# Third norm's first four sums moved to GpSimd, with its places, the weight casts around it and the first O waits

## The chip, the cores and the metric

The kernel runs as one program on the 8 cores of one Trainium2 chip (two dies, cores 0 to 3 and 4 to 7). Each core works on its own inputs and none waits for another. The metric is the device time in microseconds of the slowest core. The median before the change is 1034.12 us of 3 runs (1031.01 to 1035.41).

## The reference

Two transformer layers with a layer norm behind each block, x of shape (4, 4096, 1024). Cut to what is computed:

```python
x = layernorm(x + softmax_causal(x Wq (x Wk)^T / sqrt(128)) (x Wv) Wo)       # first norm
x = layernorm(x + x + top2_gated_lora(x))                                    # second norm
# retention: A[t, s] = (Q K^T)[t, s] * 0.99^(t-s) for t >= s, else 0
x = layernorm(x + reshape(transpose(A (x W_V))))                             # third norm
x = layernorm(x + (silu(x Wg^T / 127) * (x Wu^T / 127)) Wd^T / 127)          # fourth norm
```

The transpose and reshape in the retention mean that one row of its output, as the third norm takes it, holds values of one feature over time. So it is written to DRAM (`od`) feature by feature and read back row by row, and the rows of the second norm's result that belong to it are gathered from DRAM (`x2d`) by index.

## The kernel before

Core 2b + h works on batch b. Attention and retention are computed for all 4096 rows, in eight windows of 512 rows; the FFN for the core's half, 2048 rows, in four passes of 512.

**The order of work** is written out by hand. A counter p (the "place") runs from 0 to NP - 1, and each engine's program walks through all places and issues, at each, what tables assign to it: steps of causal attention (`steps_at`), projections, the output product `wo`, the LoRA (`mid`, `bs`), and the groups of the retention (`r_groups`). Window n of the retention takes 28 places: sixteen with Q groups on the even ones (query times a merged weight, 8 products) and T groups on the odd ones (update of the running state by the window before, 4 products), then four V groups, four A groups (scores inside the window) and four O groups (output). NP - 28 is the first Q group of the last window, NP - 12 its first V group, NP - 4 its first O group. An O group has products with the state (`state_part`, 8 each, none in window 0) and four products of V and A.

**Queues.** Every engine runs its own instructions in order; waits on semaphores block what is behind them. Groups write to PSUM banks of a ring (`r_ring`), six banks in the last windows and three in the first ones. ScalarE empties Q and V banks (L791, L795) and copies the state (L870), VectorE empties T, A and O banks (L977, L962, L969). A group of TensorE waits until the bank, used some groups earlier, is empty. L668, L675, L682 are the Q, V and A products, L631 the state's, L696 the O, L701 the T products.

**The third norm**, first four tiles of 128 rows (f = 0 to 3), falls into the last window at the places `LN3`, relative to NP. `ln3_sum(f)` on VectorE waits for the tile of `od` (`o_ld`) and for the gathered tile (`g_ld`), adds the two bf16 tiles into an fp32 buffer `yb` (two of these, so tile 2 waits until tile 0 is normalised), and takes statistics of it (L947); every second tile it aggregates them. One place later `ln3_act` on ScalarE waits for these (L774, then L777 for the reciprocal root), for VectorE's bias, and writes two normalised tiles (L926), after which SyncE stores each to DRAM (L1366) and transposes it by DMA (L1372). The FFN's first product waits for all four transpositions.

**GpSimd** sums exponentials in the first attention (L1324) and issues, in order, the weight casts (int32 in DRAM to bf16 in SBUF, L1240), one per FFN block h of 128 hidden units, and the gathers (L1255). Blocks 0 to 4 are asked for near 290 us; blocks 5 to 10 when the last `wo` product and the first norm's last loaded transposition are done; then four gathers as soon as the last window's rows are in DRAM; then blocks 11 to 18; blocks 19 and up wait for the transpositions of x3. In the FFN, L751 are the gate and up products (16 per block), L764 the down products.

Of the kernel before, what the change touches and what calls it, by code (L numbers as in the profile page):

```python
# [24 lines left out]
NW = T // 512  # L25
# [22 lines left out]
LN2 = (-15, -9)  # L48
LN3 = (-26, -26, -23, -16)
LN3_0 = tuple(NP + i for i in LN3)  # L50
# [17 lines left out]
ME_V = (0, 1, 1, 1, 1, 1, 1, 0, 1, 1, 0, 0, 0, 0, 1, 1)  # L68
SPLIT = (1,)


# [177 lines left out]
def build_F():  # L249
# [22 lines left out]
    with contextlib.ExitStack() as st_:  # L272
# [169 lines left out]
        def pe_prog(t):  # L442
# [199 lines left out]
            def group(key):  # L642
# [41 lines left out]
                elif kind == "O":  # L684
# [4 lines left out]
                    if n and c < 3:  # L689
                        r_ring.wait_free(t, ("O", n, c + 1))  # L690
                        new_bank(("O", n, c + 1))
                        state_part(n, c + 1)
                    if c == 0:
                        r_ring.wait_emptied(t, *[(kd, n, i) for kd in "VA" for i in range(4)])
                    for i in range(4):
                        mm = t.matmul(bank[:, 128 * i:512], Vp[i][:, 128 * c:128 * (c + 1)],  # L696
                                      AT[i][:, 128 * i:512], start=(n == 0 and i == 0), stop=(i == 3))
# [71 lines left out]
        def act_prog(s):  # L769
# [73 lines left out]
            for p in range(NP):  # L843
# [56 lines left out]
                for i in range(2):  # L900
                    if p == LN3_0[2 * i + 1] + 1:
                        ln3_act(s, rstd, 0, i)

            for q in range(4):
                if q:
                    ln4_act(s, rstd, 4 * q - 1)
                for h in range(NH + 3):
# [6 lines left out]
                    for i in range(2):  # L914
                        if q < 3 and h == LN3_H[q][i] + 2:
                            ln3_act(s, rstd, q + 1, i)
                for j in range(3):
                    ln4_act(s, rstd, 4 * q + j)
            ln4_act(s, rstd, 15)

        def ln3_act(s, rstd, q, p):
            c = 2 * q + p + 1
            rstd(rs2[:], mv2[:, :, 1], ln3_mv, c, ln3_rs)
            s.wait_ge(ln3_nb, c)
            for i in range(2):
                s.activation(o_tile(4 * q + 2 * p + i), yb[i], AF.Identity, scale=rs2[:, i:i + 1],  # L926
                             bias=nb2[:, i:i + 1]).then_inc(x3_sb, 1)

# [15 lines left out]
        def dve_prog(v):  # L944
# [139 lines left out]
            def ln3_sum(f):  # L1084
                q, i = f // 4, f % 2
                v.wait_ge(o_ld[f % 4], 16 * (q + 1))
                v.wait_ge(g_ld[f % 4], 16 * (q + 1))
                if f < 2:
                    v.wait_ge(x2_sb, 32)
                elif f % 4 < 2:  # L1090
                    v.wait_ge(x3_sb, 4 * q)
                    if q >= 2:
                        v.wait_ge(y_st[i], 16 * (2 * q - 2))
                else:
                    v.wait_ge(x3_sb, f - 1)
                v.tensor_tensor(yb[i], o_tile(f), res_tile(f), OP.add).then_inc(y3_sb, 1)  # L1096
                v.wait_ge(y3_sb, f + 1)
                stats(yb[i], st2[:, i, :], bn3)
                if i:
                    v.wait_ge(bn3, 2 * f + 2)  # L1100
                    v.bn_aggr(mv2[:, 0, :], st2[:, 0, :])
                    v.bn_aggr(mv2[:, 1, :], st2[:, 1, :]).then_inc(ln3_mv, 1)
# [134 lines left out]

        def pool_prog(g):
            def cast(dst, src, done):
                g.dma_start(out=dst, in_=src).then_inc(done, 16)  # L1240
# [51 lines left out]
            for p in range(NP):  # L1292
# [17 lines left out]
                for k, j in steps_at(p):  # L1310
# [10 lines left out]
                    else:  # L1321
                        g.wait_ge(acc_sb, n - first_step(NSUM))
                        a = acc[k % 2][:, q0:512]
                        g.tensor_tensor(a, a, pr[:, q0:512], OP.add).then_inc(acc_sb, 1)  # L1324
            for h in range(5, 21):
                if h == 5:
                    m_ring.wait_filled(g, ("wo", 7, 3, 1))
                    g.wait_ge(x1T_ld, 448)
                if h == 12:
                    g.wait_ge(x1_sb, 32)  # L1330
                if h == 11:
                    g.wait_ge(x2T_ld, 512)
                    for f in range(4):
                        gather(f)
                if h == 16:
                    m_ring.wait_emptied(g, ("bs", 7, 3, 0), ("bs", 7, 3, 1))
# [187 lines left out]
```

## Time and profile before

| | |
|---|---|
| median of 3 runs | 1034.12 us |
| the profiled execution | 1034.32 us |
| its span on the slowest core (5) | 1032.7 us |
| spans of the eight cores | 1027.1 to 1032.7 us |
| TensorE busy (matmul) | 1006.0 us, 97% |
| VectorE, ScalarE, GpSimd busy | 43%, 39%, 14% |
| DMA engines, mean traffic | 105 GB/s |
| share of TensorE in the chain that ended last | 93% |

Columns of the views. A timeline row has start and duration in us, the engine, the line, the operation, out<-in with shape and type, the count, and in brackets the idle time of the engine ahead of it and who ended it; a row may merge several instructions. A row of the windows view has the stretch and its length, then for PE (TensorE), PEld (its weight loads), DVE (VectorE), ACT (ScalarE) and POOL (GpSimd) the busy us with the count of instructions, then the granted TensorE clock (1.00 is 2.4 GHz), the DMA engines' busy share and GB/s. "DMA to landing" is the time from the issue of a transfer to its completion. A group row ends in busy us and mean ns of one, then idle time ahead.

### The profile page before, as it was taken

To read this page: it belongs to the slowest core of one execution; us is meant where nothing else is said; L and a number is where in the kernel's file an instruction comes from. 1 tells how busy PE (TensorE), PEld (TensorE's weight loads), DVE (VectorE), ACT (ScalarE), POOL (GpSimd) and SP (SyncE) were. 2 spreads that over 40 slices of the span, in tenths; PEclk is the share of its full clock that TensorE was granted. 3 is DMA by queue.
4 is the path that set the end of the run, shared out by engine and by line. 5 is a ranking of instruction groups with operands and counts; after the bars stand their busy time and mean duration, and the time that the engine had idled before them with its cause. 6 is when DMAs were issued, how large, how long until landed. Compare 5 with 4: busy or idle time off the path is not lost.

```text
span 1032.7 us, 16146 instructions; the slowest of 8 cores (1027.1 to 1032.7 us)
## 1 busy us (share of the span) xinstructions
PE 1006.0 (97%) x5331; PEld 486.1 (47%) x5331; DVE 439.7 (43%) x815; ACT 404.3 (39%) x654; POOL 141.4 (14%) x158
## 2 busy tenths in 40 slices
PE   5999999999999999999899999999999999999997
PEld 4655444454554444445344444444444444444443
DVE  2243747565647474844521334243232333222123
ACT  3577546555546564542511312233022313121111
POOL 3123601323123431013020100000000000000000
PEclk9999999999999999999999999999999999999999
DMA  9999655455594535389999683232022201210002
GB/s 172 156 147 206 120 122 123 123 94 130 106 202 95 133 88 138 93 148 183 187 182 175 102 147 113 82 82 62 1 82 62 72 11 41 82 42 1 1 31 71
DMA packets 124687, 108.55 MB, mean 105 GB/s; under 512 B 83776, under 2 KB 100288, under 8 KB 124608
## 3 DMA queue, kind: packets, MB, share of 16 engines
q1 hardware_dynamic: 102816, 69.04, 27.7%
q0 software_dynamic: 21648, 38.29, 23.8%
q8 instruction: 46, 0.75, 0.3%
q14 instruction: 33, 0.27, 0.1%
q10 hardware_dynamic: 144, 0.20, 0.1%
HBM read 95.46 MB, written 25.17 MB: 117 GB/s over the span
## 4 chain that ended last, share of the span: by engine, by line
PE 93%; DMA 2%; DVE 2%; issue 1%; ACT 1%; SPq 0%; POOL 0%; DVEq 0%; ACTq 0%; POOLq 0%
PE pb L751 32%; PE pb L764 16%; PE pb L668 10%; PE pb L675 5%; PE pb L701 4%; PE pb L631 4%; PE pb L526 3%; PE pb L682 3%; PE pb L541 3%; PE pb L658 3%; PE pb L464 2%; PE pb L626 1%; PE pb L616 1%; PE pb L696 1%; PE pb L568 1%; PE pb L469 1%
## 5 line engine op out<-in xcount | busy, mean ns | idle before, releaser
L751 PE MATMUL pb<-arena 128*128 128x512 bf16 x1536 | 332.2, 379 | 0.0
L751 PEld LDWEIGHTS pb<-arena 128*128 128x128 bf16 x1536 | 150.3, 98 | 181.0
L764 PE MATMUL pb<-arena 128*128 128x512 bf16 (+2 forms) x792 | 166.5, 373 | 0.0
L1227 DVE SCALAR_TENSOR_TENSOR arena<-pb,arena 128x512 bf16<-128x512 f32 x96 | 65.9, 691 | 222.3 <-PE pb L751 187.2
L913 ACT ACTIVATE arena<-pb 128x512 bf16<-128x512 f32 x96 | 56.5, 597 | 216.2 <-PE pb L751 216.1
L668 PE MATMUL pb<-arena 128*128 128x512 bf16 x512 | 121.3, 381 | 2.3 <-ACT arena L791 2.3
L764 PEld LDWEIGHTS pb<-arena 128*128 128x128 bf16 x792 | 76.6, 98 | 89.6
L1324 POOL TENSOR_TENSOR arena<-arena 128x512 f32<-128x512 f32 (+3 forms) x81 | 89.2, 1101 | 152.9 <-ACT arena L856 149.6
L947 DVE BATCH_NORM_STATS2 st<-arena 128x6 f32<-128x512 f32 x160 | 102.9, 685 | 10.3 <-DVE arena L1068 2.5
L856 ACT ACTIVATE arena<-pb 128x512 bf16<-128x512 f32 (+2 forms) x144 | 78.8, 559 | 32.1 <-PE pb L526 20.1
L668 PEld LDWEIGHTS pb<-arena 128*128 128x128 bf16 x512 | 49.9, 98 | 61.7 <-issue 4.4
L791 ACT ACTIVATE arena<-pb 128x512 bf16<-128x512 f32 x64 | 38.1, 596 | 82.9 <-PE pb L668 82.9
L774 ACT ACTIVATE rs<-mv,epsc 128x2 f32<-128x2 f32 (+3 forms) x49 | 14.4, 294 | 131.7 <-DVE mv L1125 92.3
L1255 POOL DMA_INDIRECT arena<-x2d,gidx_s x16 | 15.5, 969 | 336.3 <-DVE arena L1096 266.8
L1118 DVE SCALAR_TENSOR_TENSOR arena<-pb,arena 128x512 f32<-128x512 f32 (+2 forms) x33 | 22.3, 675 | 89.8 <-PE pb L764 86.7
L675 PE MATMUL pb<-arena 128*128 128x512 bf16 x256 | 60.0, 379 | 0.0
L701 PE MATMUL pb<-arena 128*128 128x512 bf16 x224 | 58.4, 384 | 1.2 <-DVE arena L977 1.2
L977 DVE SCALAR_TENSOR_TENSOR arena<-arena,pb 128x512 f32<-128x512 f32 x48 | 32.8, 685 | 59.2 <-PE pb L701 58.6
L526 PE MATMUL pb<-arena 128*128 128x512 bf16 (+2 forms) x144 | 51.8, 360 | 3.6 <-ACT arena L856 2.8
L1068 DVE SCALAR_TENSOR_TENSOR arena<-arena,pb 128x512 f32<-128x512 bf16 x64 | 42.1, 681 | 30.0 <-PE pb L626 29.0
L1050 DVE SCALAR_TENSOR_TENSOR arena<-pb,rinv,arena 128x512 f32<-128x512 f32 x64 | 47.2, 740 | 13.3 <-PE pb L568 13.1
L541 PE MATMUL pb<-arena 128*128 128x512 bf16 (+2 forms) x144 | 51.8, 361 | 1.1 <-DVE arena L1188 0.9
(148 smaller groups left out, 915.3 us busy)
## 6 DMA issues: line engine op xcount, KB each, us to landing
arena<-x SPq DMA_DIRECT2D x7, 2048.0 KB, 10.2
arena<-wgu POOLq DMA_DIRECT2D x23, 512.0 KB, 16.1
x2d<-arena SPq DMA_DIRECT2D x32, 256.0 KB, 2.7
y<-arena SPq DMA_DIRECT2D x15, 512.0 KB, 2.9
arena<-xT POOLq DMA_DIRECT2D x6, 1024.0 KB, 26.1
arena<-wdT POOLq DMA_DIRECT2D x3, 2048.0 KB, 35.1
od<-arena SPq DMA_DIRECT2D x32, 128.0 KB, 2.4
arena<-od SPq DMA_DIRECT2D x16, 256.0 KB, 6.3
```

Source lines behind the costliest of these rows:

```text
L526: mm = t.matmul(pb[n % 2][:, q0:512], KT[:, 128 * j:128 * (j + 1)], QT[k % 2][:, q0:512], start=True, stop=not diag)
L541: mm = t.matmul(pb[2][:, q0:512], V0[:, 128 * j:128 * (j + 1)], pt[n % 4][:, q0:512], start=(j == 0), stop=(j == 4 * k + 3))
L668: mm = t.matmul(bank[:], M_s[:, ch, 128 * m:128 * (m + 1)], x2T[n % 2][:, ch, :], start=(ch == 0), stop=(ch == 7))
L675: mm = t.matmul(bank[:], x2T[n % 2][:, ch, 128 * i:128 * (i + 1)], wv1_s[:, ch, :], start=(ch == 0), stop=(ch == 7))
L701: mm = t.matmul(bank[:], x2[n % 2][i][:, 128 * m:128 * (m + 1)], Vp[i], start=(i == 0), stop=(i == 3))
L751: mm = t.matmul(bank[:], wsb[:, ch, :], x3T[q % 2][:, ch, :], start=(ch == 0), stop=(ch == 7))
L764: mm = t.matmul(pb[b][:, 0:hi - lo], hs[h][:, 128 * j:128 * (j + 1)], wd_blk[h // 8][:, h % 8, lo:hi], start=(h == 0), stop=(h == NH - 1))
L856: s.activation(pt[n % 4][:, q0:512], pb[n % 2][:, q0:512], AF.Exp, scale=SCALE_QK).then_inc(ex_sb, 1)
L913: s.activation(hs[h], pb[2 * (h % 4)][:], AF.Silu, scale=INV127).then_inc(gs_sb, 1)
L947: v.bn_stats(dst[:, 6 * h:6 * (h + 1)], src[:, 512 * h:512 * (h + 1)]).then_inc(seen, 1)
L1227: v.scalar_tensor_tensor(hs[h], pb[2 * (h % 4) + 1][:], INV127, hs[h], OP.mult, OP.mult).then_inc(hs_sb, 1)
L1324: g.tensor_tensor(a, a, pr[:, q0:512], OP.add).then_inc(acc_sb, 1)
```

## The change

- `LN3` is moved: the statistics of the first four tiles go from NP-26, -26, -23, -16 to NP-23, -22, -18, -13. ScalarE's root and tiles stood one place behind the second sum of a pair, both tiles at once (NP-25, NP-15); now root and first tile stand there (NP-21, NP-12), the second tile one place later.
- The sums of these four tiles are made by GpSimd, behind the four gathers; VectorE takes only their statistics.
- The four gathers and four sums stand ahead of block 15 instead of block 11.
- Blocks 5 to 8 are asked for when the first attention's last product is done; the wait that stood ahead of block 5 stands ahead of block 9.
- In an O group with c = 0, the wait for all V and A banks ahead of the four products becomes a wait per product for the V and A bank that it reads.
- Sums of the later passes stay on VectorE; ScalarE's part is only split into two functions.

```diff
--- before.py
+++ after.py
@@ -46,7 +46,7 @@
 MID = -21
 BS = (-20, -20, -18, -17, -12, -12, -11, -10)
 LN2 = (-15, -9)
-LN3 = (-26, -26, -23, -16)
+LN3 = (-23, -22, -18, -13)
 LN3_0 = tuple(NP + i for i in LN3)
 LN3_H = ((14, 22), (4, 14), (7, 19))
 WO_0 = (27, 29, 32, 37, 39, 41, 49, 55)
@@ -67,6 +67,7 @@
 XE_V = (0, 0, 1, 1, 1, 1, 0, 0, 1, 0, 0, 0, 1, 0, 0, 1)
 ME_V = (0, 1, 1, 1, 1, 1, 1, 0, 1, 1, 0, 0, 0, 0, 1, 1)
 SPLIT = (1,)
+GATHER_H = 15
 
 
 LAST = ((6, 0, 512), (7, 512, 896), (0, 896, 1024))
@@ -690,9 +691,9 @@
                         r_ring.wait_free(t, ("O", n, c + 1))
                         new_bank(("O", n, c + 1))
                         state_part(n, c + 1)
-                    if c == 0:
-                        r_ring.wait_emptied(t, *[(kd, n, i) for kd in "VA" for i in range(4)])
                     for i in range(4):
+                        if c == 0:
+                            r_ring.wait_emptied(t, ("V", n, i), ("A", n, i))
                         mm = t.matmul(bank[:, 128 * i:512], Vp[i][:, 128 * c:128 * (c + 1)],
                                       AT[i][:, 128 * i:512], start=(n == 0 and i == 0), stop=(i == 3))
                 else:
@@ -899,7 +900,10 @@
                             x2_tile(w, 2 * h + p - ln2_at(w, h) - 1)
                 for i in range(2):
                     if p == LN3_0[2 * i + 1] + 1:
-                        ln3_act(s, rstd, 0, i)
+                        ln3_rstd(s, rstd, 0, i)
+                    for j in range(2):
+                        if p == LN3_0[2 * i + 1] + 1 + j:
+                            ln3_tile(s, 2 * i + j)
 
             for q in range(4):
                 if q:
@@ -913,18 +917,21 @@
                         s.activation(hs[h], pb[2 * (h % 4)][:], AF.Silu, scale=INV127).then_inc(gs_sb, 1)
                     for i in range(2):
                         if q < 3 and h == LN3_H[q][i] + 2:
-                            ln3_act(s, rstd, q + 1, i)
+                            ln3_rstd(s, rstd, q + 1, i)
+                            ln3_tile(s, 4 * q + 4 + 2 * i)
+                            ln3_tile(s, 4 * q + 5 + 2 * i)
                 for j in range(3):
                     ln4_act(s, rstd, 4 * q + j)
             ln4_act(s, rstd, 15)
 
-        def ln3_act(s, rstd, q, p):
-            c = 2 * q + p + 1
-            rstd(rs2[:], mv2[:, :, 1], ln3_mv, c, ln3_rs)
-            s.wait_ge(ln3_nb, c)
-            for i in range(2):
-                s.activation(o_tile(4 * q + 2 * p + i), yb[i], AF.Identity, scale=rs2[:, i:i + 1],
-                             bias=nb2[:, i:i + 1]).then_inc(x3_sb, 1)
+        def ln3_rstd(s, rstd, q, p):
+            rstd(rs2[:], mv2[:, :, 1], ln3_mv, 2 * q + p + 1, ln3_rs)
+            s.wait_ge(ln3_nb, 2 * q + p + 1)
+
+        def ln3_tile(s, f):
+            i = f % 2
+            s.activation(o_tile(f), yb[i], AF.Identity, scale=rs2[:, i:i + 1],
+                         bias=nb2[:, i:i + 1]).then_inc(x3_sb, 1)
 
         def ln4_act(s, rstd, f):
             b = f % 2
@@ -1083,17 +1090,16 @@
 
             def ln3_sum(f):
                 q, i = f // 4, f % 2
-                v.wait_ge(o_ld[f % 4], 16 * (q + 1))
-                v.wait_ge(g_ld[f % 4], 16 * (q + 1))
-                if f < 2:
-                    v.wait_ge(x2_sb, 32)
-                elif f % 4 < 2:
-                    v.wait_ge(x3_sb, 4 * q)
-                    if q >= 2:
-                        v.wait_ge(y_st[i], 16 * (2 * q - 2))
-                else:
-                    v.wait_ge(x3_sb, f - 1)
-                v.tensor_tensor(yb[i], o_tile(f), res_tile(f), OP.add).then_inc(y3_sb, 1)
+                if q:
+                    v.wait_ge(o_ld[f % 4], 16 * (q + 1))
+                    v.wait_ge(g_ld[f % 4], 16 * (q + 1))
+                    if f % 4 < 2:
+                        v.wait_ge(x3_sb, 4 * q)
+                        if q >= 2:
+                            v.wait_ge(y_st[i], 16 * (2 * q - 2))
+                    else:
+                        v.wait_ge(x3_sb, f - 1)
+                    v.tensor_tensor(yb[i], o_tile(f), res_tile(f), OP.add).then_inc(y3_sb, 1)
                 v.wait_ge(y3_sb, f + 1)
                 stats(yb[i], st2[:, i, :], bn3)
                 if i:
@@ -1236,6 +1242,15 @@
             ln4(15)
 
         def pool_prog(g):
+            def ln3_sum(f):
+                g.wait_ge(o_ld[f], 16)
+                g.wait_ge(g_ld[f], 16)
+                if f < 2:
+                    g.wait_ge(x2_sb, 32)
+                else:
+                    g.wait_ge(x3_sb, f - 1)
+                g.tensor_tensor(yb[f % 2], o_tile(f), res_tile(f), OP.add).then_inc(y3_sb, 1)
+
             def cast(dst, src, done):
                 g.dma_start(out=dst, in_=src).then_inc(done, 16)
 
@@ -1322,16 +1337,19 @@
                         g.wait_ge(acc_sb, n - first_step(NSUM))
                         a = acc[k % 2][:, q0:512]
                         g.tensor_tensor(a, a, pr[:, q0:512], OP.add).then_inc(acc_sb, 1)
+            g.wait_ge(pv_mm, first_step(NW))
             for h in range(5, 21):
-                if h == 5:
+                if h == 9:
                     m_ring.wait_filled(g, ("wo", 7, 3, 1))
                     g.wait_ge(x1T_ld, 448)
                 if h == 12:
                     g.wait_ge(x1_sb, 32)
-                if h == 11:
+                if h == GATHER_H:
                     g.wait_ge(x2T_ld, 512)
                     for f in range(4):
                         gather(f)
+                    for f in range(4):
+                        ln3_sum(f)
                 if h == 16:
                     m_ring.wait_emptied(g, ("bs", 7, 3, 0), ("bs", 7, 3, 1))
                 if h == 19:
```

## Rows read from the trace of the kernel before

**Rows 1.** The page, first part: engine, busy us, share of the span, instructions.
```profile
...
PE 1006.0 (97%) x5331; PEld 486.1 (47%) x5331; DVE 439.7 (43%) x815; ACT 404.3 (39%) x654; POOL 141.4 (14%) x158
...
```

**Rows 2.** Cores view: span and mean granted TensorE clock.
```profile
...
core 1: 1030.4 us, clock 0.999
...
core 4: 1032.2 us, clock 0.997
core 5: 1032.7 us, clock 0.997
core 6: 1029.6 us, clock 0.998
core 7: 1028.6 us, clock 0.998
...
```

**Rows 3.** Windows, 490 to 510 us, cores 1, 4, 5, 6; columns explained above.
```profile
...
490.00:510.00 20.00, 18.32 (x86) 8.16 (x85) 14.63 (x25) 11.94 (x21) 1.39 (x3) 1.00 1.03 175
...
490.00:510.00 20.00, 17.56 (x74) 7.31 (x73) 14.67 (x25) 10.32 (x18) 1.05 (x2) 0.91 1.03 179
...
490.00:510.00 20.00, 16.54 (x70) 6.85 (x68) 14.80 (x25) 9.97 (x18) 0.95 (x2) 0.91 1.03 194
...
490.00:510.00 20.00, 19.14 (x89) 8.58 (x89) 13.63 (x24) 13.04 (x23) 0.51 (x1) 1.00 1.02 183
...
```

**Rows 4.** Timeline of TensorE, core 5: start, us, line, shape, idle before.
```profile
...
482.94 1.89 PE L668 MATMUL pb<-arena 128*128 128x512 bf16 x8
...
485.54 1.89 PE L668 MATMUL pb<-arena 128*128 128x512 bf16 x8
...
499.68 2.44 PE L668 MATMUL pb<-arena 128*128 128x512 bf16 x8 [2.27 <-ACT arena L791]
...
529.46 10.74 PE L751 MATMUL pb<-arena 128*128 128x512 bf16 x49
```

**Rows 5.** Timeline of ScalarE, core 5, around the third norm.
```profile
...
487.52 0.60 ACT L791 ACTIVATE arena<-pb 128x512 bf16<-128x512 f32 x1 [1.99 <-PE pb L668]
495.73 0.30 ACT L774 ACTIVATE rs<-mv,epsc 128x2 f32<-128x2 f32 x1 [7.61 <-DVE mv L1102]
...
498.96 0.57 ACT L791 ACTIVATE arena<-pb 128x512 bf16<-128x512 f32 x1
...
```

**Rows 6.** Timeline of VectorE, core 5, same stretch.
```profile
...
489.66 1.23 DVE L1096 TENSOR_TENSOR arena<-arena 128x1024 f32<-128x1024 bf16 x1 [3.10 <-DMA arena<-x2d,gidx_s]
...
492.64 1.23 DVE L1096 TENSOR_TENSOR arena<-arena 128x1024 f32<-128x1024 bf16 x1 [0.36 <-DMA arena<-x2d,gidx_s]
...
```

**Rows 7.** Timeline of GpSimd, core 5: eight weight casts behind the gathers.
```profile
...
486.60 4.35 POOL L1240 DMA_DIRECT2D arena<-wgu  x8
...
```

**Rows 8.** Groups of GpSimd's instructions, shapes apart: its adds in the first attention.
```profile
...
L1324 POOL TENSOR_TENSOR arena<-arena 128x512 f32<-128x512 f32 x72 | 83.2, 1155 | 139.5 <-ACT arena L856 136.7 <-POOL arena L1324 0.2
...
```

**Rows 9.** Last four of eight weight casts (issued 488.8 to 490.3).
```profile
...
DMA to landing us min/median/max: 22.1/27.0/30.6
```

**Rows 10.** First x3 transposition (issued 498.40): issue to landing.
```profile
...
DMA to landing us min/median/max: 23.1/23.1/23.1
```

**Rows 11.** DMA issues: all transpositions of the kernel, median us to landing.
```profile
...
arena<-arena SPq DMA_TRANSPOSE x76, 3.2
...
```

**Rows 12.** Timeline of SyncE, core 5: the last of the four transpositions.
```profile
...
524.03 1.32 SPq L1372 DMA_TRANSPOSE arena<-arena  x1
...
```

**Rows 13.** Load of x issued at 285.38, to landing; first use of 396.24's load.
```profile
...
DMA to landing us min/median/max: 12.7/12.7/12.7
413.43 0.74 DVE L1050 SCALAR_TENSOR_TENSOR arena<-pb,rinv,arena 128x512 f32<-128x512 f32 x1
...
```

**Rows 14.** Timelines of TensorE and VectorE, core 5, first O groups.
```profile
...
171.29 1.25 PE L696 MATMUL pb<-arena 128*128 128x512 bf16 x8 [0.66 <-DVE arena L962]
...
174.28 0.70 PE L696 MATMUL pb<-arena 128*128 128x512 bf16 x4 [0.98 <-DVE arena L969]
...
...
173.49 0.64 DVE L969 TENSOR_TENSOR arena<-pb,arena 128x512 bf16<-128x512 f32 x1
...
```

## Prediction, made before the changed kernel was run

> **What bounds the kernel now.** I began with the page's first part: TensorE is busy for 1006.0 of 1032.7 us [rows 1]. No other engine comes near, so only idle or slowed TensorE time can be won. The cores view comes next, since the metric is the slowest core. Cores 4 and 5 end last, at 1032.2 and 1032.7 us, core 1 at 1030.4, core 6 at 1029.6, core 7 at 1028.6, and the three others lie below core 7 [rows 2]. The reader should see that repairing core 5 alone wins no more than its lead over the next core.
>
> The windows view of every core between 490 and 510 us shows what sets them apart [rows 3]. Core 5's TensorE is busy for 16.54 of 20 us (3.46 idle) at a mean granted clock of 0.91, so part of the rest ran at 1.2 instead of 2.4 GHz; 0.09 x 20 = 1.80 us more are lost, 5.26 in all. Core 4 loses 2.44 + 1.80 = 4.24, core 1 loses 1.68, core 6 loses 0.86.
>
> The three timelines say why. In the last retention window TensorE alternates Q groups (L668) and T groups (L701), one pair each 2.60 us (485.54 - 482.94) [rows 4]. ScalarE empties the Q banks in program order, and the first half of the third norm sits at place NP-25, right after the second Q group. Having emptied that at 487.52, ScalarE waits 7.61 us for the statistics, and the next Q bank is emptied only at 498.96 [rows 5]. The ring has six banks, so the group that needs that bank starts at 499.68, after 2.27 us idle [rows 4]. VectorE is what ScalarE waits for. It sat 3.10 us idle until the first gathered tile was there (489.66) and summed the second at 492.64, with T banks to empty behind that [rows 6]. So the stall begins with gathers that land after their consumer stands ready, and two engines are blocked behind them in order.
>
> **The change, part by part.** Time on core 5 is told from the trace of before; without the loss the FFN would start at 529.46 - 5.26 = 524.2 [rows 3, 4].
>
> *Places of the norm.* The first two statistics move from NP-26 to NP-23 and NP-22, ScalarE's wait from NP-25 to NP-21. NP-28 is the group at 482.94, so NP-22 is at 482.94 + 3 x 2.60 = 490.7, and ScalarE comes to its wait some 1.8 us later, at about 492.5. By then it has emptied the Q banks of NP-24 and NP-22, which it held before. The first bank now held is that of NP-20, and it is needed six groups later, at NP-14, 482.94 + 7 x 2.60 = 501.1. That is the time from which a late norm costs anything.
>
> *Four sums on GpSimd.* An add of 128x512 takes GpSimd 1.155 us [rows 8]; 1024 columns are 2.31, against 1.23 on VectorE [rows 6], so each sum is 1.08 longer and VectorE is relieved of 4 x 1.23. With gathers as late as now: sum 0 is 489.7 to 492.0, sum 1 is 492.6 to 494.9. In the trace of before the second sum ended at 492.64 + 1.23 = 493.9 and ScalarE's next eviction stood at 498.96, 5.1 us for two statistics, the aggregates, the root and two tiles of 1.2; with one tile in place of two that is 3.9, so the bank of NP-20 is emptied at 498.8. It is wanted at 501.1: 2.3 us in hand, no wait. Eight casts no longer start at 486.60 in the middle of the gathers [rows 7], which should land them earlier, not later. Sum 2 waits for the first tile (about 497.6) and ends at 499.9; its statistics are placed at NP-18, and the T bank behind them is wanted by the second V group near 505.5, so 3 to 4 us are in hand. Sum 3 waits for the second tile (about 500.4) and ends at 502.7; statistics at NP-13 (503.7), the last two tiles at 508 to 511.
> Cost on the path: 0. If this cover is gone, each us that the gathers or sums are late beyond 2.3 costs one us.
>
> *Casts held behind the sums.* Blocks 15 to 18 start after sum 3, at 502.7, and not at 486.60. FFN products come 49 in 10.74 us [rows 4], 3.5 us for the 16 of a block, so block 15 is wanted at 524 + 15 x 3.5 = 577; as weights they are in time. What they can delay is the four transpositions of x3, which the FFN's first product waits for. The first of these took 23.1 us from issue to landing beside the backlog [rows 10], where the median one takes 3.2 [rows 11]; it landed at 498.4 + 23.1 = 521.5, and the last cast at 490.3 + 30.6 = 520.9 [rows 9]: a transposition in this stretch comes through as the backlog ends. Eight casts took 520.9 - 486.6 = 34.3 us, 4.3 each. In the new order, transpositions 0 and 1 (497.6 and 500.4) find no backlog. Four casts from 502.7 end near 502.7 + 17.2 = 519.9; transpositions 2 and 3, asked for at about 509 and 511, land at about 520 and 523.3. The FFN starts at 524.2. Cost 0, with 0.9 us in hand on a sum of that length; bounds: nothing, since in the trace of before the last one was issued at 524.03 and no product waited for it [rows 4, 12], and 2.5 us, if four casts last 20.
>
> *Four casts asked for at the end of the attention.* Blocks 5 to 8 are issued at about 399 and not 447, into the load of the residual x (issued 396.2), which VectorE needs at 413.4 [rows 13]. The nearest row is the load issued at 285.38, with five casts issued from 289.7: it landed in 12.7 us [rows 13], and 396.2 + 12.7 = 408.9 leaves 4.5. Casts of 9 to 14 are six as before and start when the old six did. Cost 0; bounds 0 and 1 us, as eight would have to do what five did not.
>
> *O groups.* Waits per product touch only a group whose last A eviction is late. From the second window on, two groups of state products stand ahead, so nothing moves there. In the first window TensorE waits 0.66 at 171.29 for VectorE's last A eviction; with the change three of four products slip in front. But 3 us on it waits again, 0.98, for the first O bank, which VectorE empties at 173.49 behind statistics that hang on neither [rows 14]. What is won is waited for there. Value 0, bounds 0 and -0.66; more waits that are already fulfilled cost nothing.
>
> **The sum.** By rows 2 and 3: core 5 goes to 1032.7 - 5.26 = 1027.4, core 4 to 1028.0, core 1 to 1028.7, core 6 to 1028.7; core 7 is at 1028.6. The slowest is then 1028.7, 4.0 less. The profiled execution took 1034.3 in all, 1.6 more than its span, so 1030.3. The median of the runs, 1034.12, is the same as that execution within 0.2, so no correction is made. Five us of stall are removed on core 5, but only four reach the metric.
>
> **The rivals.**
> (A) *As above*, 1030.3. For: the stall is on the slow cores alone and its chain is seen whole. 0.65.
> (B) *The FFN start waits for the last transposition.* Four casts at 4.3 us leave 0.9 us; at 5 us each 1 to 2.5 us are missed, on fast cores too. 1031.3 to 1032.8. 0.17.
> (C) *The norm still holds the Q banks*: the gain isn't there. If two sums at once took twice 2.31, the bank of NP-20 would come 2.3 us later from each, 4.6 in all, against 2.3 in hand: 2.3 us idle and a spell of slow clock as now, again on the cores whose gathers are late. 1033 to 1034.3. 0.11.
> The Trainium skill, SBUF: State Buffer, section on the two sides of SBUF, has a rule that would make this so: a VectorE instruction with two SBUF inputs and a GpSimd instruction that reads SBUF take turns on one shared port pair, the later one fully blocked. Where it held, each sum would end later by the VectorE instruction in its way. The VectorE instructions beside these sums (L947, and L977 with one input in PSUM) have one SBUF input, so by the rule they stay apart, and the chance of C stays low. No row of before shows a GpSimd sum of two bf16 tiles.
> (D) *Slower than before.* The last two transpositions are held by the casts as long as the first was now. Issued at 509, held 23.1 us, the third lands at 532, the fourth 3.2 later at 535.3, and the FFN starts 11.1 us after 524.2: on core 1 that gives 1028.7 + 11.1 + 1.6 = 1041.4. It decides from a hold of about 12 us of the third (524.2 - 3.2 - 509 = 12.0). Against it: the hold ended with the backlog, and this backlog is half as long. 0.07.
> The Trainium skill, DMA: Bandwidth & Descriptors, section on queues, rings and completion order, has the engines go round robin between queues packet by packet. By it a transposition shares with any length of backlog and doesn't wait for its end, which lies between B and D. The 23.1 us beside eight casts don't tell the two readings apart, since they end together.
>
> **How the numbers follow.** Against 1034.12, 0.5% (about what can be told from no change) is 5.2 us: faster means below 1028.95, slower above 1039.3. The forecast lies inside, by 1.3 us. The runs of before spread from 1031.0 to 1035.4, and A's cores 1, 6 and 7 are within 0.1 us of each other, so a third of A may fall below 1028.95 (0.22, with the 0.66 of the O group in it). Faster 0.23, slower 0.06, within 0.5% 0.71. Range: below, 1030.3 - 0.7 for the O group - 2.2 for scatter = 1027.4; above, C's end, 1034.4. D stays out.
>
> **What would show it.** Right: no wait of L668 for L791 and none of L701 for L977 between 480 and 510 on cores 4 and 5, clock 1.00 there, and the FFN 41.2 us after the last window's first Q group on all cores (A). GpSimd adds of about 2.3 us at 128x1024 (C if 4). The first two transpositions landing in about 3 us, the last before the first product of L751 without a wait on it (else B; a wait over 10 us, D). The 0.66 at 171 gone and the wait behind it grown to 1.6. The load of x at 396 landing within 17 us. The prediction would be wrong if the slow cores' lead came from elsewhere than this stretch, or if gathers landed later than now.

## The result, and the profile after

The changed kernel takes 1030.82 us (median of 22 runs) against 1034.05 us for the kernel before (22 runs); the ratio is 0.9975, interval 0.9966 to 0.9985. The medians take in the executions in which the cores of one die ran at a lower clock (four of the kernel before, three of the changed one), and the ratio, like every mean of runs below, leaves them out. By the ratio the kernel is 0.25% faster, less than the 0.5% set as the bound, so "within 0.5%" came out, with 1030.3 us forecast. The profiled execution took 1030.74 us, its slowest core (1) 1029.2.

The page, first part, changed kernel (engines as in [rows 1]):

```profile
...
PE 1005.6 (98%) x5331; PEld 487.6 (47%) x5331; DVE 434.6 (42%) x811; ACT 404.2 (39%) x654; POOL 149.5 (15%) x162
...
```

The cores view of the changed kernel, answering to [rows 2]:

```profile
...
core 1: 1029.2 us, clock 0.999
...
core 4: 1028.6 us, clock 0.999
core 5: 1028.0 us, clock 0.999
core 6: 1028.6 us, clock 0.999
core 7: 1027.8 us, clock 0.999
...
```

Core 5 falls from 1032.7 to 1028.0 us and core 4 from 1032.2 to 1028.6; core 1 is last now, with 1.2 us less than before. What is 4.7 us on core 5 is 3.5 in the span of the slowest core (1032.7 - 1029.2).

The windows view, 490 to 510 us, cores 1, 4, 5 and 6, answering to [rows 3]:

```profile
...
490.00:510.00 20.00, 20.00 (x94) 9.09 (x93) 10.38 (x21) 11.35 (x22) 9.44 (x8) 1.00 0.47 91
...
490.00:510.00 20.00, 20.00 (x95) 9.10 (x93) 9.91 (x21) 12.16 (x22) 10.04 (x8) 1.00 0.56 110
...
490.00:510.00 20.00, 20.00 (x95) 9.03 (x94) 9.69 (x20) 12.73 (x23) 9.63 (x8) 1.00 0.56 103
...
490.00:510.00 20.00, 19.89 (x93) 9.06 (x93) 10.13 (x21) 11.95 (x21) 9.52 (x8) 1.00 0.53 105
...
```

TensorE is busy for all 20 us on three of them at a clock of 1.00; core 6 shows 0.11 less, though its timeline has no wait there. The DMA share (ahead of GB/s) falls from 1.03 to about 0.5, since the casts wait.

Timelines of core 1. TensorE, answering to [rows 4, 14]; ScalarE, to [rows 5]; GpSimd, to [rows 6, 7]:

```profile
...
176.00 0.70 PE L697 MATMUL pb<-arena 128*128 128x512 bf16 x4 [1.50 <-DVE arena L976]
...
484.84 1.89 PE L669 MATMUL pb<-arena 128*128 128x512 bf16 x8
...
525.89 9.44 PE L752 MATMUL pb<-arena 128*128 128x512 bf16 x43
```

```profile
...
496.50 0.30 ACT L775 ACTIVATE rs<-mv,epsc 128x2 f32<-128x2 f32 x1 [0.78 <-DVE mv L1108]
...
497.45 1.24 ACT L933 ACTIVATE arena<-arena,nb,rs 128x1024 bf16<-128x1024 f32 x1 [0.36 <-DVE nb L1089]
498.59 0.58 ACT L792 ACTIVATE arena<-pb 128x512 bf16<-128x512 f32 x1
...
```

```profile
...
488.83 4.20 POOL L1252 TENSOR_TENSOR arena<-arena 128x1024 f32<-128x1024 bf16 x2 [2.19 <-DMA arena<-x2d,gidx_s]
498.83 4.25 POOL L1252 TENSOR_TENSOR arena<-arena 128x1024 f32<-128x1024 bf16 x2 [5.80 <-ACT arena L933]
503.03 2.22 POOL L1255 DMA_DIRECT2D arena<-wgu  x4
...
```

The last window's first Q group starts at 484.84 and the FFN at 525.89, 41.05 later with no wait, and so on all eight cores; on core 5 of before it was 46.5. GpSimd adds two tiles in 4.20 us, from 488.83, and ScalarE's wait for the statistics is down to 0.78 us. The eviction of the Q bank of NP-20 starts at 498.59 and ends 0.58 us later, at 499.17; the bank was wanted at 484.84 + 7 x 2.59 = 502.97: 3.8 us in hand. On all eight cores this eviction starts 13.8 us behind the first Q group, although the second sum ends anywhere from 7.3 to 9.8 us behind it. So it is the places, and not the gathers, that set this time now. The four casts start at 503.03.

SyncE on core 1, transpositions 2 and 3 of x3, answering to [rows 12]:

```profile
...
511.28 4.67 SPq L1390 DMA_TRANSPOSE arena<-arena  x1
...
516.61 3.65 SPq L1390 DMA_TRANSPOSE arena<-arena  x1
...
```

Issue to landing of transposition 2 (511.28) and then of the four casts (min, median, max), answering to [rows 10] and [rows 9]:

```profile
...
DMA to landing us min/median/max: 10.0/10.0/10.0
```

```profile
...
DMA to landing us min/median/max: 7.2/11.5/15.6
```

The fourth cast, issued at 504.7, lands at 504.7 + 15.6 = 520.3, transposition 2 at 521.3, and transposition 3, which took 6.2 us, at 522.8. That is 3.1 us ahead of the FFN; the least over the cores is 2.2 us, on core 6.

### The profile page after: what moved, and what is told of

Read it like the earlier page. It is cut to its first block, busy times and chain, and to the rows that moved or that the text cites. A ratio compares the mean times of both kernels' runs of the same rounds, so it can differ in the third digit from the quotient of the medians.

```text
span 1029.2 us, 16178 instructions; the slowest of 8 cores (1026.6 to 1029.2 us)
## 1 busy us (share of the span) xinstructions
PE 1005.6 (98%) x5331; PEld 487.6 (47%) x5331; DVE 434.6 (42%) x811; ACT 404.2 (39%) x654; POOL 149.5 (15%) x162
## 4 chain that ended last, share of the span: by engine, by line
PE 96%; DVE 1%; DMA 1%; issue 1%; ACT 0%; POOL 0%; DVEq 0%; ACTq 0%; POOLq 0%
PE pb L752 32%; PE pb L765 16%; PE pb L669 11%; PE pb L676 5%; PE pb L702 5%; PE pb L632 5%; PE pb L683 3%; PE pb L527 3%; PE pb L542 3%; PE pb L659 3%; PE pb L465 2%; PE pb L697 2%; PE pb L627 1%; PE pb L617 1%; PE pb L569 1%; PE pb L470 1%
```

## Experiments

Each ratio is to the kernel before on the same chip. The runs came in three groups, each on one chip, and the kernel before had its median there at 1034.2 (four runs from places_only on), 1036.3 (four from no_early_casts on) and 1035.3 us (the last three), so times are compared by ratios. The intervals of the ratios between 0.9972 and 0.9986 overlap, since the kernel before itself scatters by several us. Within a chip the means of the runs tell more: sums_on_vector had 1030.9 us, places_only 1031.9 and old_places 1032.0, with a standard deviation of 0.7 to 0.9 over 10 to 12 runs each. On the last chip changed_again had 1032.5 and casts_only 1033.3, with 1.1 to 1.2 each, and these two are not told apart clearly.

| run | ratio | interval |
|---|---|---|
| changed kernel | 0.9975 | 0.9966 to 0.9985 |
| changed_again | 0.9975 | 0.9965 to 0.9985 |
| places_only | 0.9984 | 0.9971 to 0.9997 |
| old_places | 0.9986 | 0.9974 to 0.9998 |
| casts_only | 0.9981 | 0.9970 to 0.9993 |
| sums_on_vector | 0.9974 | 0.9959 to 0.9988 |
| o_waits_only | 1.0008 | 0.9993 to 1.0022 |
| no_early_casts | 1.0076 | 1.0052 to 1.0099 |
| eight_behind_sums | 1.0114 | 1.0090 to 1.0138 |
| sums_twice | 1.0056 | 1.0027 to 1.0085 |
| norm1_one_later | 1.0016 | 1.0003 to 1.0029 |
| last_stats_behind_O | 0.9972 | 0.9960 to 0.9985 |

### The changed kernel once more

No edit; run beside casts_only and last_stats_behind_O as their measure.

> The changed kernel itself, as the measure for the two beside it, since the last chip's times of the kernel before lay 2 us above the first one's. No Q or T wait, the FFN 41.05 us after the last window's first Q group on all cores, 0.2 to 0.3% below the kernel before if this chip keeps the clock up.

Measured: 0.9975 again, and no Q or T wait on any core, with the FFN 41.05 us after the first Q group on all eight.

### The places alone

```diff
-LN3 = (-26, -26, -23, -16)
+LN3 = (-23, -22, -18, -13)
```
With it goes ScalarE's part with one tile at each place (the split of the tiles, from here on); VectorE keeps its sums.

> Kernel before with the four statistics (and VectorE's own sums) at NP-23, -22, -18, -13 and ScalarE's tiles apart; GpSimd's order, casts and O waits as before. Theory (the stall was only ScalarE and VectorE standing at the norm too early): no wait of the Q or T groups between 480 and 510 us on any core, the clock 1.00 there, 1030.5 to 1031.8 us, about 0.25% below before. The eight casts behind the gathers are left, so the last transposition may make the FFN wait up to 1.5 us. Rival (GpSimd's sums or the held casts are needed, as the gathers stay late): waits of 1 to 3 us for ScalarE remain on cores 4 and 5, time within 0.1% of before.

Measured: 0.9984. No core shows a wait of a Q or T group. What is new stands at the FFN; the timeline of TensorE, core 0:

```profile
...
526.82 33.40 PE L751 MATMUL pb<-arena 128*128 128x512 bf16 x154 [1.37 <-DMA arena<-arena]
```

The FFN waits 1.37 us for a transposition there, and 0.6 to 1.2 on cores 1, 5 and 6. So the places, with the split, take the stall away, and the eight casts behind the gathers give part of it back, as the theory said. On every core the eviction of the NP-20 bank starts 16.4 us behind the first Q group and ends 1.1 us before the bank is wanted. The second tile takes 1.1 us of ScalarE's time, so an estimate from these rows is that the places without the split would have nothing in hand. No run has them so.

### The old places in the changed kernel

```diff
-LN3 = (-23, -22, -18, -13)
+LN3 = (-26, -26, -23, -16)
```

> Changed kernel with LN3 back at -26, -26, -23, -16; sums on GpSimd, held and early casts and the O waits stay. Theory: ScalarE still comes to its wait after the second Q group and holds the next Q bank. The second sum ends near 493 and one tile instead of two stands ahead of that bank, so it is emptied near 497.5 instead of 499.0: about half the stall stays, 1 to 2 us idle on the cores with late gathers, 1031.5 to 1033 us. Rival (lateness of the gathers behind the casts was the cause, places do nothing): no wait, time as the changed kernel's, 1030.8.

Measured: 0.9986. TensorE on core 1:

```profile
...
496.70 1.02 PE L702 MATMUL pb<-arena 128*128 128x512 bf16 x4 [0.50 <-DVE arena L984]
498.87 1.89 PE L669 MATMUL pb<-arena 128*128 128x512 bf16 x8 [1.14 <-ACT arena L792]
...
```

Six of eight cores lose between 0.4 and 2.3 us (their FFN starts 41.4 to 43.3 us after the first Q group, against 41.05), with no wait over 1.14. About half the stall is left, as the theory said. What is gone is not due to earlier statistics: VectorE starts the last aggregate 10.9 us behind the first Q group here (mean of the eight cores) and 10.2 in the trace of before. It is the second tile, which no longer stands ahead of the Q bank, as the section on the casts alone shows. The gains of the parts overlap and don't add.

### The O waits alone

```diff
-                        r_ring.wait_emptied(t, *[(kd, n, i) for kd in "VA" for i in range(4)])
+                            r_ring.wait_emptied(t, ("V", n, i), ("A", n, i))
```

> Kernel before with the wait per product in the O groups, nothing else. Theory: the 0.66 us idle ahead of the first O group stays in front of its fourth product instead of the first, three products slip ahead of it, and the wait for the first O bank grows from 0.98 to about 1.6 us, as VectorE empties it at the same time: time within 0.1% of before. Rival (the idle time is won): 0.7 us less on every core, 0.07%.

Measured: 1.0008, no difference. The waits view of TensorE, core 5 (total, times, longest):

```profile
...
PE pb L696 <- DVE arena L969: 1.5, 1, 1.5
...
```

The 0.66 us are gone and the wait behind them went from 0.98 to 1.5 us, on all eight cores, and so in the changed kernel.

### The sums back on VectorE

```diff
                     for f in range(4):
                         gather(f)
-                    for f in range(4):
-                        ln3_sum(f)
```

> Changed kernel with the four sums back on VectorE at the new places; blocks 15 to 18 follow the gathers at once (487 us), blocks 5 to 8 stay early. Theory: with the new places VectorE's 4 x 1.23 us find room; no wait of Q or T groups, FFN start not later than in the changed kernel, time within 0.05% of it, 1030.8 us. Rival (VectorE's relief carries part of the gain): waits of T or Q groups on the cores with late gathers, 0.5 to 2 us more than the changed kernel.

Measured: 0.9974. Cores view, the two slowest:

```profile
...
core 4: 1027.8 us, clock 0.999
...
core 6: 1027.8 us, clock 1.000
...
```

No core waits in the Q or T groups, and all start the FFN 41.05 us after the first Q group. GpSimd's sums, and holding the casts behind them, gain no time that is measured, although the gathers land later here (core medians 6.4 to 8.5 us against 5.5 to 6.9 in the changed kernel). What they buy is cover: ScalarE on core 1 empties the bank of NP-20 here at

```profile
...
499.41 0.58 ACT L792 ACTIVATE arena<-pb 128x512 bf16<-128x512 f32 x1
...
```

That is 16.4 us behind the first Q group (483.00), which leaves 1.1 us in hand; in the changed kernel it is 3.8. So far no execution looked at has needed the difference.

### No early casts

```diff
-            g.wait_ge(pv_mm, first_step(NW))
             for h in range(5, 21):
-                if h == 9:
+                if h == 5:
```

> Changed kernel with blocks 5 to 8 no longer asked for at 400 us: blocks 5 to 14, ten instead of six, start together near 449, ahead of the last window's transpositions and the gathers. Ten casts at 3.8 to 4.3 us end near 490. Theory of the prediction (a transposition beside casts comes through as the backlog ends): those of x2 asked for from 465 on land near 490, the last window's first Q group waits 6 to 8 us, 1037 to 1040 us in all. Rival (engines share between queues, so each transposition takes about 8 us whatever is behind it): at most 2 us, 1031 to 1033 us. Second rival (early casts do nothing): 1030.8.

Measured: 1.0076. Timelines of core 0, TensorE, SyncE and GpSimd (after.py's lines):

```profile
...
495.17 3.57 PE L669 MATMUL pb<-arena 128*128 128x512 bf16 x8 [7.52 <-DMA arena<-arena]
...
470.14 16.52 SPq L1438 DMA_TRANSPOSE arena<-arena  x1
...
452.52 5.33 POOL L1255 DMA_DIRECT2D arena<-wgu  x10 [52.11 <-DMA arena<-arena]
...
```

The first Q group waits 7.52 us for a transposition of x2; the second one's issue alone took SyncE 16.52 us. With all eight cores the wait is 5.6 to 9.1. The early casts are no side matter: with the gathers moved behind block 14, the window's start waits for the backlog unless they are there. The time was 1044.4 us, above what either theory gave: the clock falls behind the gap, and this chip starts 2 us higher. The eight products of the first Q group take 3.57 us and not 1.89, and the FFN starts 42.5 to 44.6 us behind that group on the eight cores, against 41.05, though no Q or T group waits.

### Eight casts behind the sums

```diff
-GATHER_H = 15
+GATHER_H = 11
```

> Changed kernel with gathers and sums ahead of block 11 instead of 15, so eight casts start after the fourth sum, near 503 us, and not four. This is rival D of the prediction brought about: the backlog lasts 34 us, to about 537. Theory (hold until the backlog ends): the third transposition lands near 537 and the fourth 3 us later, the FFN waits 14 to 16 us, 1045 to 1048 us with the slow clock behind the gap. Rival (round robin sharing): third and fourth land near 520 and 526, the FFN waits 0 to 2 us, 1031 to 1033.

Measured: 1.0114, 1048.8 us. TensorE on core 1:

```profile
...
541.29 4.06 PE L752 MATMUL pb<-arena 128*128 128x512 bf16 x10 [12.18 <-DMA arena<-arena]
```

Issue to landing of transposition 2 (issued 514.34) and then of the eight casts (the last issued 509.8):

```profile
...
DMA to landing us min/median/max: 24.6/24.6/24.6
...
DMA to landing us min/median/max: 7.4/17.8/28.5
```

Transposition 2 lands at 538.9, the last cast at 538.3. Transposition 3, issued behind it at 519.63, lands at 540.8, and the FFN waits 12.18 us (8.3 to 10.0 on the other cores). With four casts these two were at 521.3 (transposition 2) and 520.3 (the last cast). The hold follows the backlog: 10.0 us beside four casts, 24.6 beside eight. Rival D was real; four casts instead of eight keep clear of it.

### The sums made twice

```diff
+                g.tensor_tensor(yb[f % 2], o_tile(f), res_tile(f), OP.add).then_inc(twice, 1)
+                g.wait_ge(twice, f + 1)
                 g.tensor_tensor(yb[f % 2], o_tile(f), res_tile(f), OP.add).then_inc(y3_sb, 1)
```

> Changed kernel with each of GpSimd's four sums made twice (2.12 us more each; the result is the same). This measures the cover of the sums, 2.3 us in the prediction. Theory: the first pair ends 4.2 us later and just reaches the time at which the bank of NP-20 is wanted, 0 to 1.5 us idle in the Q, T or V groups; the four casts start some 6 us later, near 509, and end near 526, so that the FFN waits 2 to 4 us: 1032.5 to 1036 us. Rival (the sums have far more cover than 2.3 us): no wait anywhere, 1030.8.

Measured: 1.0056. Timelines of core 0, GpSimd and TensorE:

```profile
...
493.38 2.12 POOL L1253 TENSOR_TENSOR arena<-arena 128x1024 f32<-128x1024 bf16 x1 [1.75 <-DMA arena<-x2d,gidx_s]
...
515.01 2.23 POOL L1258 DMA_DIRECT2D arena<-wgu  x4
...
512.84 5.12 PE L677 MATMUL pb<-arena 128*128 128x512 bf16 x23 [0.52 <-DVE arena L985]
...
535.76 9.45 PE L753 MATMUL pb<-arena 128*128 128x512 bf16 x35 [4.15 <-DMA arena<-arena]
```

Each add takes 2.12 us. TensorE waits 0.52 us in the V groups here (1.4 to 1.6 on five cores, up to 1.1 in the Q groups on four), then 4.15 us for the transposition, as the casts start only at 515.01. The FFN starts 43.5 to 48.9 us after the first Q group on the eight cores. The first pair of sums ends 4.2 us later than it would, and half the cores show no wait of a Q group for it, so the cover of the sums is some 4 us or more, and what costs most behind it are the late casts (1.8 to 4.3 us at the FFN).

### The casts alone

The changed kernel with `LN3` as before and the sums on VectorE (both edits above). The split of the tiles and the O waits stay in.

> Changed kernel with the old places and VectorE's own sums: what is left of the change is blocks 5 to 8 early, so that four casts and not eight start behind the gathers at 487 us, and the O waits. Theory: the gathers that make the stall land while the first of these casts already run, four or eight, so the stall of the Q and T groups is about that of before (1 to 3.5 us idle on the cores with late gathers) and the time within 0.1% of before. Rival (the length of the backlog makes the gathers late): stall gone or under 1 us, 1031 us.

Measured: 0.9981, and the expected time was missed. Windows view, 490 to 510 us, cores 0 and 4:

```profile
...
490.00:510.00 20.00, 18.69 (x85) 8.23 (x86) 15.10 (x25) 11.43 (x20) 0.70 (x2) 1.00 1.06 189
...
490.00:510.00 20.00, 18.64 (x87) 8.17 (x85) 15.10 (x25) 12.22 (x21) 0.00 (x0) 1.00 1.05 199
...
```

Three cores (0, 4 and 6) lose 1.2 to 1.4 us, the others at most 0.2, and the clock is 1.00 everywhere; before, two lost 2.4 and 3.5 with the clock at 0.91. The gathers landed little sooner (mean of the core medians 7.2 us against 7.6 before), and VectorE's last aggregate starts 10.2 us behind the first Q group in both traces (mean of the eight cores). So in this execution the theory held for the statistics: they come as late as before. What it left out is that the split of the tiles is still in this kernel. Core 4 of both traces shows what that does, ScalarE and then TensorE; first the kernel before:

```profile
...
495.08 0.30 ACT L774 ACTIVATE rs<-mv,epsc 128x2 f32<-128x2 f32 x1 [6.59 <-DVE mv L1102]
...
496.03 2.37 ACT L926 ACTIVATE arena<-arena,nb,rs 128x1024 bf16<-128x1024 f32 x2 [0.36 <-DVE nb L1082]
498.31 0.57 ACT L791 ACTIVATE arena<-pb 128x512 bf16<-128x512 f32 x1
...
499.03 1.18 PE L668 MATMUL pb<-arena 128*128 128x512 bf16 x3 [2.27 <-ACT arena L791]
```

Then casts_only:

```profile
...
495.64 0.30 ACT L775 ACTIVATE rs<-mv,epsc 128x2 f32<-128x2 f32 x1 [6.64 <-DVE mv L1109]
...
496.59 1.24 ACT L933 ACTIVATE arena<-arena,nb,rs 128x1024 bf16<-128x1024 f32 x1 [0.36 <-DVE nb L1089]
497.73 0.58 ACT L792 ACTIVATE arena<-pb 128x512 bf16<-128x512 f32 x1
...
498.45 1.89 PE L669 MATMUL pb<-arena 128*128 128x512 bf16 x8 [1.13 <-ACT arena L792]
```

ScalarE waits for the statistics for the same time, 6.59 and 6.64 us. From the root to the next Q eviction it is 3.23 us with two tiles ahead of the bank and 2.09 with one, and TensorE's wait falls from 2.27 to 1.13 us; the clock in 490 to 510 us is 0.91 there and 1.00 here. The other cores agree: an aggregate 9.9 us behind the first Q group goes with a wait of 0.95 us before (core 7) and with none here (core 3). The split is thus a part of the change with a worth of its own, some 1.1 us of wait on a core that stalls, and the clock's fall where it spares that. Whether four casts instead of eight behind the gathers add to it is not shown: the lateness of the statistics differs by more than that from one execution to the next (o_waits_only, whose code in this stretch is that of before, has the last aggregate 11.2 us behind the first Q group). No run has the early casts without the split, or the split at the old places without the early casts.

### Two attempts on the first O bank

```diff
-SH_W = (0, 0, 0, 0, 0, 0, 0, 0)
+SH_W = (0, 0, 1, 0, 0, 0, 0, 0)
```

> Changed kernel with window 2's output products and first norm one place later (SH_W[2] = 1), so that VectorE empties the first O bank ahead of the last statistics. Theory (the wait per product won nothing because the idle time stood again at that bank, 1.5 us): the 1.5 us go on every core, and with the shorter way to the FFN 1029.2 to 1029.8 us, 0.12 to 0.15% below the changed kernel. Rival (VectorE's whole work up to there is the bound, or the later norm makes a new wait): 1030.8 or more.

Measured: 1.0016, slower than the kernel before, where the changed kernel has 0.9975. The waits view of TensorE, core 1:

```profile
...
PE pb L669 <- DVE arena L976: 1.6, 1, 1.6
PE pb L697 <- DVE arena L969: 1.4, 1, 1.4
...
PE pb L627 <- DVE arena L1057: 0.8, 1, 0.8
...
```

The idle time stands at three other banks, 3.8 us instead of 1.5. The second attempt moves no product, only VectorE's statistics and the root:

```diff
-    return base(w) + LN1 + SH_W[w] if w else LN1_0[1]
+    return base(w) + LN1 + SH_W[w] + (w == 2) if w else LN1_0[1]
...
+                if (k, j) != (2, 3):
+                    wo_tail(k, j)
...
+                    if w == 2 and p == ln1_at(w):
+                        wo_tail(2, 3)
```

> Changed kernel in which VectorE takes the last statistics of window 2's first norm one place later, behind the first two O banks, with ScalarE's root one place later too; no product moves. In the run with the norm moved as a whole the 1.5 us came back as waits of 1.6, 1.4 and 0.8 us, since VectorE's other work moved too. Theory: the O bank is empty 1.3 to 1.7 us earlier, the 1.5 us idle shrink below 0.5 and nothing late follows, so 0.7 to 1.5 us less than the changed kernel beside it (0.07 to 0.15%). Rival (VectorE is full up to there, the wait only moves on to the next Q or T bank): same as the changed kernel.

Measured: 0.9972 beside 0.9975 for changed_again, which is no difference. VectorE and TensorE, core 1:

```profile
...
174.11 1.31 DVE L976 TENSOR_TENSOR arena<-pb,arena 128x512 bf16<-128x512 f32 x2
175.33 1.28 DVE L954 BATCH_NORM_STATS2 st<-arena 128x6 f32<-128x512 f32 x2
...
178.88 1.02 PE L702 MATMUL pb<-arena 128*128 128x512 bf16 x4 [0.80 <-DVE arena L976]
...
```

VectorE empties two O banks ahead of the statistics and the wait of 1.5 us is gone, but 0.6 to 0.8 us come back at a T bank behind them. Of 1.5 us half is won in the trace, too little for these intervals.

## Why the prediction was right, and where it was off

The time, 1030.82, lies 0.5 us above the forecast and inside the range; the change of 0.25% is smaller than the 0.37% that 1034.12 to 1030.3 makes, with an interval up to 0.34%.

- *The stall and who holds it*: shown. places_only takes the waits away; old_places leaves half of them. But it is places and split together that do it. The prediction had the split only as a figure inside a sum ("one tile in place of two") and gave it no part of its own, and casts_only shows that it takes 1.1 us off each stalled core at the old places.
- *Which cores stall*: the prediction took cores 4 and 5 from one execution. In the 31 runs of the kernel before that the ratio of places_only rests on, each of the eight cores is the slowest at least twice, core 2 nine times. Its list was also short by one: core 7 waits 0.95 us for the same eviction in the trace of before and was left at 1028.6, which does not change the maximum.
- *The slowest core*: the sum forecast 1028.7 (cores 1 and 6), 1028.0 and 1027.4 (4 and 5); measured 1029.2, 1028.6, 1028.6, 1028.0. They lie between 0.1 below and 0.6 above. Nothing of that is behind the last window's first Q group: core 1 started it at 484.84 us and not at 484.19 as in its trace of before. The step that was off in size is the sum's use of one execution's core spans: a core's span varies by more than that from run to run (core 1 of the changed kernel between 1027.3 and 1029.2 us), and the sum took one value of each. All but four of the 22 runs of before lie between 1030.5 and 1036.5 us, where the changed kernel keeps most of its own within 1030.0 to 1031.7: the stall is of another size in each execution, and the 4.0 us of one profile stood for 2.6 in the ratio. That the forecast still came within 0.5 us of the median is luck in part.
- *The cover of the sums*, 2.3 us: mis-sized on the safe side. It counted to the start of the eviction, which takes 0.6 us itself, so it was 1.7 by its own working; 3.8 us were measured on every core of the trace. An add of 1024 columns took 2.10 to 2.12 and not 2.31 us, and the gathers landed in 5.3 to 7.7 us on cores 1 and 5 (7.6 to 9.4 on core 5 before). sums_twice shows the order of the cover.
- *VectorE's relief* was put at nothing on the path: sums_on_vector bears it out. It raises the cover of the Q bank from 1.1 to 3.8 us.
- *The FFN's start*: four casts were to last 17.2 us and did 17.3 (503.03 to 520.3); 0.9 us in hand were forecast and 3.1 measured on core 1: the casts started 18.2 us behind the first Q group and not 19.8, and the last transposition landed 1.5 us behind the one before it and not 3.3. Rivals B and C didn't come about; two sums took 4.20 us together with VectorE at work beside them, so nothing held them up. B's wait did show in places_only, up to 1.37 us, with eight casts started earlier. D's mechanism did when it was brought about; its hold was put at 23.1 and was 24.6 with eight casts. The Trainium skill's rule of sharing by packets between queues (DMA: Bandwidth & Descriptors, section on queues, rings and completion order) was read in the prediction as a transposition that doesn't wait for the backlog's end. The runs show 10.0 us beside four casts and 24.6 beside eight, each time up to the end of the backlog, so that reading does not hold here, and the measurement decides.
- *The early casts*: cost 0 held, but the row chosen for it was too kind. The load of x landed in 16.3 us and not 12.7. The landing, then VectorE's first use, core 0:

```profile
...
DMA to landing us min/median/max: 16.3/16.3/16.3
```

```profile
...
413.52 0.74 DVE L1057 SCALAR_TENSOR_TENSOR arena<-pb,rinv,arena 128x512 f32<-128x512 f32 x1
...
```

  Issued at 396.4, it was there at 412.7, 0.8 us ahead of its use at 413.52, where 4.5 were forecast. A bound of 1 us stood for that case. What they are worth was not costed at all: without them the window's start waits 5.6 to 9.1 us.
- *The O waits*: won and given back, 0.98 to 1.5 us, as worked out.

## What to carry to other kernels

Read all cores before costing a repair, and take the maximum over the cores after it: a stall that sits on two cores is worth only their lead over the others, and its share in one execution is not its share in the median. The core that stalls can be another one in the next execution. Where engines run in order, look first for an instruction that stands too early; here later places and one tile less ahead of the bank ended the stall, and taking the sums off VectorE added cover but no time. When a part of a change is tried alone, write down what else the trial still carries: the run meant for the casts carried the split, and the split is what its waits show. Before moving bulk loads, write down which small transfers are issued inside their backlog and when it ends; here the same casts, placed otherwise, cost 1.0 and 1.4% (the ratios of no_early_casts and eight_behind_sums against 0.9975).

## What was not expected of the hardware

A DMA transposition beside a backlog of software-queue casts came through about 0.4 to 1.1 us behind the last cast's landing on every core, with four casts (8.9 to 10.8 us from its issue) as with eight (21.1 to 24.6 us); the first two, issued with none in the way, took 3.0 to 3.4 us. Idle gaps of TensorE of up to 1.7 us in one stretch left its granted clock at 1.00; 1.19 and 2.27 us close together on core 5 of before brought the mean of 20 us down to 0.91, part of it at 1.2 GHz (0.50 from 501 to 504 us). A single gap of that size can go with either: in o_waits_only a single gap of 2.26 us on core 6 went with a mean of 0.91, and one of 2.27 us on core 4 with 1.00.
